# Depthwise convolution in paired 64x64 TensorE tiles, similarity products in 64-row tiles

## The reference, cut to what the change touches

An image has 56x56 = 3,136 positions of 64 channels. The first stage multiplies every position with every other (similarity, clipped at zero, squared) and applies the result to the projected image. The conformer block that follows has a depthwise convolution of 31 taps over the 3,136 tokens.

## Time and profile before

| what | value |
|---|---|
| median of 3 runs | 1026.86 us (1026.18 to 1028.16) |
| the profiled execution | 1027.23 us, span 1025.4 us on the slowest core (cores 1020.5 to 1025.4) |
| TensorE busy over the span | 936.2 us (91%) |
| VectorE, ScalarE, GpSimd busy | 703.9, 670.1, 165.6 us |
| similarity stage, 35 to 185 us | of 150.00 us TensorE 147.60, VectorE 101.19, ScalarE 77.37, GpSimd 53.88 |
| convolution, 768.5 to 797.8 us | of 29.30 us TensorE 29.24, VectorE 29.05, ScalarE 12.29, GpSimd 25.39 |
| after it, 797.8 to 813.0 us | of 15.20 us TensorE 0.03, VectorE 14.78; granted TensorE clock 0.61 |
| and 813.0 to 818.3 us | of 5.30 us TensorE 5.30; granted clock 0.51 |

### The profile page before, as it was taken

One profiled execution on the slowest core, in us unless ns is written; L12 is line 12 of the kernel. 1 busy time (PEld: TensorE's weight loads), 2 busy tenths in 40 slices (PEclk: granted clock), 3 DMA queues, 4 the chain that ended last, 5 costly groups with the idle time before them and its releaser, 6 DMA issues. The chain is left out here.

```text
span 1025.4 us, 14423 instructions; the slowest of 8 cores (1020.5 to 1025.4 us)
## 1 busy us (share of the span) xinstructions
PE 936.2 (91%) x5460; PEld 339.1 (33%) x5460; DVE 703.9 (69%) x932; ACT 670.1 (65%) x1286; POOL 165.6 (16%) x125
## 2 busy tenths in 40 slices
PE   4999999898598999999999999999999498899998
PEld 3444444443333222222222222222245244233333
DVE  3776666427698898887887888830159826877775
ACT  3645555776356667777777787789874187555564
POOL 0577000006000000000000000000108201233443
PEclk9999999998789799999999999999999699999999
DMA  7000000001700000000000000000000000000000
GB/s 197 1 1 1 1 1 1 0 1 30 159 1 1 1 1 1 1 2 1 1 1 1 2 1 1 1 1 1 1 0 1 0 1 1 1 6 10 6 6 10
DMA packets 10373, 11.59 MB, mean 11 GB/s; under 512 B 7904, under 2 KB 8736, under 8 KB 10144
## 3 DMA queue, kind: packets, MB, share of 16 engines
q1 hardware_dynamic: 9632, 8.41, 3.6%
q0 software_dynamic: 384, 1.61, 0.7%
q10 hardware_dynamic: 288, 0.66, 0.2%
HBM read 5.05 MB, written 0.80 MB: 6 GB/s over the span
## 5 line engine op out<-in xcount | busy, mean ns | idle before, releaser
L978 ACT ACTIVATE PR<-ps 128x512 f32<-128x512 f32 (+2 forms) x700 | 337.6, 545 | 111.2 <-PE ps L941 107.9
L696 DVE TENSOR_REDUCE pmx<-ps 128x2 f32<-128x896 f32 x343 | 357.4, 1088 | 65.6 <-PE ps L684 60.5
L941 PE MATMUL ps<-QB,KB 98*128 98x512 f16 (+2 forms) x700 | 197.5, 365 | 18.0 <-DMA KB<-G 8.5
L913 PE MATMUL ps<-PR,V 128*32 128x512 f32 (+2 forms) x1400 | 169.7, 559 | 0.0
L442 DVE TENSOR_TENSOR PR<-PR 128x784 f32<-128x784 f32 x100 | 99.8, 1040 | 49.4 <-ACT PR L532 49.4
L941 PEld LDWEIGHTS ps<-QB,KB 98*128 98x128 f16 x700 | 56.8, 98 | 224.8 <-ACT PR L978 159.9
L532 ACT ACTIVATE PR<-ps 128x784 f32<-128x784 f32 x100 | 77.4, 822 | 72.1 <-PE ps L407 72.1
L684 PE MATMUL ps<-G,hall 64*128 64x448 f16 x560 | 91.9, 363 | 9.9 <-DVE pmx L696 9.7
L1185 ACT ACTIVATE PR<-ps 128x448 f32<-128x448 f32 x112 | 61.0, 546 | 50.4 <-PE ps L1135 49.5
L1216 DVE TENSOR_TENSOR PR<-PR,ps 128x448 f32<-128x448 f32 x112 | 69.2, 620 | 33.2 <-ACT PR L1185 33.2
L1459 POOL TENSOR_SCALAR X<-X,par 128x392 f32<-128x392 f32 x4 | 5.1, 1285 | 478.7 <-POOLq L887 478.7
(11 more groups left out here) (219 smaller groups left out, 953.2 us busy)
## 6 DMA issues: line engine op xcount, KB each, us to landing
QB<-Z SPq DMA_DIRECT2D x8, 196.0 KB, 6.5
KB<-G SPq DMA_DIRECT2D x8, 196.0 KB, 8.5
KB<-in_w_e SPq DMA_DIRECT2D x2, 512.0 KB, 7.8
xt<-in_x SPq DMA_DIRECT2D x2, 392.0 KB, 7.2
KB<-XHL POOLq DMA_DIRECT2D x4, 196.0 KB, 6.5
QB<-XHL POOLq DMA_DIRECT2D x4, 196.0 KB, 8.9
out<-V SPq DMA_DIRECT2D x7, 112.0 KB, 2.0
tab<-in_tables ACTq DMA_DIRECT2D x1, 576.0 KB, 4.2
```

Of the source, the lines that this page charges most:

```text
L696: dve.tensor_reduce(pmx[:, 2 * n:2 * n + 2, kc:kc + 1], ps[:, 3 + 2 * (g % 2):5 + 2 * (g % 2), 0:QC], AX.X, ALU.max).then_inc(max_read[g % ...
L913: mm = pe.matmul(ps[32 * h:32 * h + 32, 7, 0:w], V[:, k, 32 * h:32 * h + 32], PR[:, k % PV_SLOTS, h, 0:w], start=(k == 0), stop=(k == KT - 1))
L941: pe.matmul(ps[:, score_bank(i, n), 0:AWIDTHS[i]], KB[0:MROW + 2, h, key0(j):key0(j) + 128], QB[0:MROW + 2, h, chunk(i)], start=True, stop ...
L978: act.activation(PR[:, j % PV_SLOTS, h, 0:AWIDTHS[i]], ps[:, score_bank(i, n), 0:AWIDTHS[i]], ACT.Exp).then_inc(exp_ready, 1)
```

```diff
-PE_TAPS, POOL_TAPS = 11, 7
+PE_TAPS = 20
-        dwdiag = sb("dwdiag", [128, PE_TAPS, 128])
+        dwdiag = sb("dwdiag", [128, PE_TAPS, C])
...
-        XK = QB[:, 0, :]
...
-        CI = prf[:, 0:HALF + 2 * PAD]
+        CI, CX = [prf[:, k * (HALF + 2 * PAD):(k + 1) * (HALF + 2 * PAD)] for k in range(2)]
+        SWAPS = [slice(CH * c + 2 * PAD if c else 0, CH * (c + 1) + 2 * PAD) for c in range(NCH)]
+        SWAP_PARTS = [c + 1 for c in range(NCH)]
-        TAPSUM, TAP = OS[:, 0:HALF], [OS[:, HALF:T], Z[:, :]]
...
-                for h in range(2):
-                    half = slice(HALF * h, HALF * (h + 1))
-                    dve.wait_ge(lo_ready, 2 * NCH)
-                    dve.tensor_copy(XK[0:64, half], XHL[0:64, 0, half]).then_inc(xk_ready, 1)
-                    dve.tensor_copy(XK[64:128, half], XHL[64:128, 1, half]).then_inc(xk_ready, 1)
...
@@ -402,14 +398,16 @@
                 i, j = divmod(n, KT)
                 pe.wait_ge(relu_ready, n + 1)
                 s = n % SIM_SLOTS
-                for h in range(2):
-                    for part in range(2):
-                        mm = pe.matmul(ps[:, 2 * s + h, 0:CH], XK[:, key0(j):key0(j) + 128],
-                                       XHL[:, part, ds(i * CH + HALF * h, CH)], start=(part == 0), stop=(part == 1))
+                terms = ((0, 0), (0, 1), (1, 0))
+                for t, (key_part, part) in enumerate(terms):
+                    for h in range(2):
+                        rows = slice(C * h, C * (h + 1))
+                        mm = pe.matmul(ps[:, 2 * s + h, 0:CH], XHL[rows, key_part, key0(j):key0(j) + 128],
+                                       XHL[rows, part, ds(i * CH + HALF * h, CH)], start=(t == 0), stop=(t == len(terms) - 1))
                 mm.then_inc(sim_ready, 1)
-                if KT - len(small) <= n < KT:
-                    pe_small_shift(pe, n - (KT - len(small)))
-                if n == KT - 1:
+                if n == SHIFT_AT:
+                    for k in range(len(small)):
+                        pe_small_shift(pe, k)
                     pe_shifts(pe)
 
...
+            SHIFT_AT = 13
...
                 for k in range(PE_TAPS):
-                    step(pool.tensor_scalar(dwdiag[:, k, :], tb("ident"), dw_sb[:, k:k + 1], None, ALU.mult))
+                    step(pool.tensor_scalar(dwdiag[:, k, :], tb("fold")[:, 0:C], dw_sb[:, k:k + 1], None, ALU.mult))
...
                     dve_square(dve, n)
-                    if n == KT - 1:
+                    if n == SHIFT_AT:
                         dve_shifts(dve)
...
+                def pe_pw2(c):
+                    pe.wait_ge(act_ready, c + 1)
+                    pe.matmul(ps[:, c, 0:CH], pw2_sb[:, :], Z[:, hcol(c)], start=True, stop=True).then_inc(pw2_ready, 1)
...
@@ -1258,12 +1261,23 @@
                 pe.wait_ge(halo_ready, 4)
                 pe.wait_ge(ci_ready, NCH)
                 for c in range(NCH):
-                    for k in range(PE_TAPS):
-                        mm = pe.matmul(ps[:, 4 + c, 0:CH], dwdiag[:, k, :], CI[:, CH * c + k:CH * (c + 1) + k], start=(k == 0), stop=(k == PE_TAPS - 1))
+                    pe.wait_ge(swap_ready, 2 * SWAP_PARTS[c])
+                    if c >= 2:
+                        pe.wait_ge(conv_ready, c - 1)
+                    for k in range(0, PE_TAPS, 2):
+                        for row in range(2):
+                            rows = slice(C * row, C * (row + 1))
+                            for swapped in range(2):
+                                out_half = 1 - row if swapped else row
+                                tap, src = k + swapped, CX if swapped else CI
+                                mm = pe.matmul(ps[C * out_half:C * (out_half + 1), 4 + 2 * (c % 2) + row, 0:CH], dwdiag[rows, tap, :],
+                                               src[rows, CH * c + tap:CH * (c + 1) + tap], start=(k == 0), stop=(k == PE_TAPS - 2))
                     mm.then_inc(pec_ready, 1)
-                for c in range(NCH):
-                    pe.wait_ge(act_ready, c + 1)
-                    pe.matmul(ps[:, c, 0:CH], pw2_sb[:, :], Z[:, hcol(c)], start=True, stop=True).then_inc(pw2_ready, 1)
+                    if c == 2:
+                        pe_pw2(0)
+                        pe_pw2(1)
+                pe_pw2(2)
+                pe_pw2(3)
 
                 pe_norm(pe, LN_FFN2, U, u_ready, CONV_U)
                 pe_norm(pe, LN_F2, Z, norm_ready, NCH * LN_FFN2, CS["ffn2"])
...
 
                 act.wait_ge(halo_ready, 4)
                 act.wait_ge(ci_ready, NCH)
-                for n in range(POOL_TAPS):
-                    k = PE_TAPS + n
-                    if n >= 3:
-                        act.wait_ge(pool_tap, n - 2)
-                    act.activation(TAP[n % 2] if n else TAPSUM, CI[:, k:k + HALF], ACT.Copy, scale=dw_sb[:, k:k + 1]).then_inc(tap_product, 1)
+                for cols in SWAPS:
+                    for row in range(2):
+                        act.activation(CX[C * row:C * (row + 1), cols], CI[C * (1 - row):C * (2 - row), cols], ACT.Copy).then_inc(swap_ready, 1)
                 for c in range(NCH):
                     act.wait_ge(conv_ready, c + 1)
                     act.activation(Z[:, hcol(c)], G[:, hcol(c)], ACT.Silu, bias=pc("bn_bias"), scale=pc("bn_scale")).then_inc(act_ready, 1)
...
                 dve.tensor_copy(CI[64:128, 0:PAD], CI[0:64, HALF:HALF + PAD]).then_inc(halo_ready, 1)
                 dve.wait_ge(halo_ready, 4)
 
-                k = PE_TAPS + POOL_TAPS
-                dve.tensor_scalar(G[:, :], CI[:, k:k + HALF], dw_sb[:, k:k + 1], None, ALU.mult).then_inc(tap_done, 1)
-                for k in range(PE_TAPS + POOL_TAPS + 1, TAPS):
-                    dve.wait_ge(tap_done, k - (PE_TAPS + POOL_TAPS))
-                    dve.scalar_tensor_tensor(G[:, :], CI[:, k:k + HALF], dw_sb[:, k:k + 1], G[:, :], ALU.mult, ALU.add).then_inc(tap_done, 1)
-                dve.wait_ge(tap_done, TAPS - PE_TAPS - POOL_TAPS)
-                dve.wait_ge(pool_tap, POOL_TAPS - 1)
-                for c in range(NCH):
-                    dve.tensor_tensor(G[:, hcol(c)], G[:, hcol(c)], TAPSUM[:, hcol(c)], ALU.add).then_inc(tap_done, 1)
+                DVE_TAPS = TAPS - PE_TAPS
+                ADD_FIRST_AFTER = DVE_TAPS // 2
+
+                def taps_done(pair, n):
+                    return 2 * DVE_TAPS * pair + 2 * (n + 1)
+
+                def tap(pair, n):
+                    k = PE_TAPS + n
+                    for c in (2 * pair, 2 * pair + 1):
+                        cols = slice(CH * c + k, CH * (c + 1) + k)
+                        if n == 0:
+                            dve.tensor_scalar(G[:, hcol(c)], CI[:, cols], dw_sb[:, k:k + 1], None, ALU.mult).then_inc(tap_done, 1)
+                        else:
+                            dve.wait_ge(tap_done, taps_done(pair, n - 1) - (c % 2 == 0))
+                            dve.scalar_tensor_tensor(G[:, hcol(c)], CI[:, cols], dw_sb[:, k:k + 1], G[:, hcol(c)], ALU.mult, ALU.add).then_inc(tap_done, 1)
+
+                def add_tensor_taps(c):
                     dve.wait_ge(pec_ready, c + 1)
-                    dve.wait_ge(tap_done, TAPS - PE_TAPS - POOL_TAPS + c + 1)
-                    dve.tensor_tensor(G[:, hcol(c)], ps[:, 4 + c, 0:CH], G[:, hcol(c)], ALU.add).then_inc(conv_ready, 1)
-                for c in range(NCH):
+                    dve.wait_ge(tap_done, taps_done(c // 2, DVE_TAPS - 1))
+                    dve.tensor_tensor(G[:, hcol(c)], ps[:, 4 + 2 * (c % 2), 0:CH], G[:, hcol(c)], ALU.add).then_inc(half_added, 1)
+                    dve.wait_ge(half_added, c + 1)
+                    dve.tensor_tensor(G[:, hcol(c)], ps[:, 5 + 2 * (c % 2), 0:CH], G[:, hcol(c)], ALU.add).then_inc(conv_ready, 1)
+
+                def add_pw2(c):
                     dve.wait_ge(pw2_ready, c + 1)
                     dve.scalar_tensor_tensor(U[:, hcol(c)], ps[:, c, 0:CH], pc("pw2_b"), U[:, hcol(c)], ALU.add, ALU.add).then_inc(u_ready, 1)
+
+                for n in range(DVE_TAPS):
+                    tap(0, n)
+                add_tensor_taps(0)
+                for n in range(DVE_TAPS):
+                    tap(1, n)
+                    if n == ADD_FIRST_AFTER:
+                        add_tensor_taps(1)
+                add_tensor_taps(2)
+                add_pw2(0)
+                add_pw2(1)
+                add_tensor_taps(3)
+                add_pw2(2)
+                add_pw2(3)
 
                 dve_norm(dve, LN_FFN2, Z)
                 dve_norm(dve, LN_F2, Z2, "cb_ffn2")
...
-
-                for n in range(1, POOL_TAPS):
-                    pool.wait_ge(tap_product, n + 1)
-                    if n >= 2:
-                        pool.wait_ge(pool_tap, n - 1)
-                    pool.tensor_tensor(TAPSUM, TAPSUM, TAP[n % 2], ALU.add).then_inc(pool_tap, 1)
-
```

More of the change, by code:

```diff
@@ L47 @@
 MSCALE = 256.0
-PE_TAPS, POOL_TAPS = 11, 7
+PE_TAPS = 20
+assert PE_TAPS % 2 == 0
 def key0(j):
@@ L176, in build @@
```

(6 more changed lines are left out.)

## The result

The changed kernel takes 1001.25 us (median of its undisturbed runs, 999.86 to 1002.45; in the others the cores of a die showed a lower clock, and these are left out). The ratio to the kernel before is 0.9744, 95% interval 0.9721 to 0.9767: some 26 us are gone. The profiled execution took 999.86 us, with a span of 997.8 us on its slowest core, core 6 as before.

The account below looks back on a forecast made before the run. TensorE was taken to bound the similarity stage, and VectorE's taps the convolution until the change makes TensorE its bound. 1026.9 - 11 (similarity) - 15 (convolution 13, clock some 2) = 1001 us, between 992 and 1014.

Parts of the forecast that it names:

- The saving of a pair of similarity steps: Similarity stage on TensorE: two steps' products take 1.21 us instead of 1.43, saving 0.22 us for two steps.
- Similarity, forecast 11 us: Similarity stage, bounded by TensorE: 0.22 us saved for two steps gives 11 us over fifty pairs.
- the experts' 64-row matmuls: Experts' stage: six 64-row matmuls of 448 columns take 0.69 us in pairs; scaled to 392 columns, twelve take 1.21 us.
- Convolution, forecast 13 us: Convolution: TensorE becomes the bound with 30 us of taps; last Silu ends near 803 instead of 816.35, 13 us earlier.
- 15% for weight loads: Convolution taps on TensorE: four side-by-side quarter matmuls take about 0.66 us, 0.76 with weight loads; 40 groups take 30 us.
- The fear that quarters on the same rows run only two at a time: Convolution: groups cost 1.33 us, taps 53 us; 1037 us if similarity pairs also gain nothing; slower by over 0.2%: 0.06.
- VectorE without GpSimd beside it: Convolution: without GpSimd, VectorE's 11 taps take about 21 us, near 26 with eight adds, so TensorE becomes the bound.
- The clock behind the convolution, forecast 2 us: pw2 and the norm behind it no longer run at a granted clock of 0.51: some 2 us more saved.
- The copies taken away ahead of the similarity stage: Ahead of similarity: the dropped copies were no longer last before this stage, so nothing was counted for them.

## Why the prediction came out

The time was forecast as 1001 us and is 1001.25. The two stages named became shorter, each by nearly the forecast amount. That the total fits to 0.3 us is luck in part. The saving of a pair of similarity steps was forecast a third too small, 5.5 us in the stage, and 4.6 us of cost that nobody had counted took most of that back; the convolution gained 1.6 us more than forecast, and the clock behind it some 1 us less.

**The cause.** Two stages became shorter: similarity by 11.9 us (152.23 to 140.37, median of the cores) and the convolution by 14.7 us (48.04 to 33.32). With the change in the similarity stage alone the kernel took 1015.89 us, 11.6 less than before by the ratio. The similarity part is the part product left out: with that product put back, in the same 64-row tiles, two steps take 2.90 us as in the kernel before and the whole kernel 1016.73 us. Half of the convolution's part is the quarter tiles: with full 128x128 diagonals (14 taps on TensorE, 17 on VectorE) and nothing on GpSimd the convolution took 40.9 us, 7.6 more than with quarters and 7.1 less than in the kernel before. In those 7.1 us are GpSimd's adds gone, the taps dealt out again and VectorE's work by chunk; what each of them brings was not measured.

**Similarity, forecast 11 us, measured 11.9: right in the sum, wrong in the step.** The prediction scaled the experts' 64-row matmuls to 1.21 us for two steps' products. They took 1.10. With the fourth product put back sixteen took 1.43 us, so a pair of 392 columns costs 0.165 us and some 0.11 us come on top, once for twelve in a row; the full-array form fits the same figures (1.43 for eight). The forecast doubled the experts' group of six, and with it such a share. So a pair of steps saves 0.33 us, not 0.22, and fifty pairs 16.5 us. What was not counted is what the new order costs. The ten small bias matmuls and the two shift matmuls, now issued together at step 13, take TensorE 3.1 us, and behind them the granted clock was 0.59 for 4.2 us. By the timeline of the changed kernel, the next second matmuls of two steps (those with the projected image) take 2.81 us to the start behind them instead of 1.47:

```profile
50.58 0.61 PE L455 MATMUL ps<-par,pw_sb 128*128 128x1 f32 x4
...
53.41 0.38 PE L461 MATMUL ps<-wv_sb,shift 64*96 64x128 f32 x2
53.72 2.88 PE L424 MATMUL ps<-PR,V 128*64 128x392 f32 x8
56.53 1.45 PE L405 MATMUL ps<-XHL 64*128 64x392 f16 x12
57.91 1.54 PE L424 MATMUL ps<-PR,V 128*64 128x392 f32 x8
```

From 50.58 to 57.91 us that is 7.33 us for one pair's work of 2.57, so 4.8 us. The clock's part is 1.6 us: on core 0 of the same execution it stayed at 1.00 behind the same block, and the same work took 5.71 us. It fell on the seven other cores; with the fourth product put back it fell on two of eight. What decides this is not shown. Spread out, the same small matmuls cost the kernel before about 2.1 us (five pairs at 3.15 instead of 2.90 us, and 0.8 for the two shift matmuls). These are lines of its timeline:

```profile
55.74 1.54 PE L426 MATMUL ps<-PR,V 128*64 128x392 f32 x8
...
57.88 0.28 PE L456 MATMUL ps<-par,pw_sb 128*128 128x1 f32 x2
58.02 0.82 PE L407 MATMUL ps<-XHL,QB 128*128 128x392 f16 x4
...
58.89 1.54 PE L426 MATMUL ps<-PR,V 128*64 128x392 f32 x8
```

Another 1.4 us went where GpSimd splits the experts' weights. One of VectorE's squares lasts 4.84 us beside it, where most take 0.97, in the kernel before as well. In the changed kernel TensorE waits 3.4 us there for VectorE, and the matmuls behind run at a granted 0.50:

```profile
66.08 10.99 DVE L441 TENSOR_TENSOR PR<-PR 128x784 f32<-128x784 f32 x6 [0.71 <-ACT PR L531]
...
68.89 4.67 POOL L500 TENSOR_TENSOR e_lo<-KB,e_hi 128x2048 f16<-128x2048 f32 x1
...
74.45 2.88 PE L424 MATMUL ps<-PR,V 128*64 128x392 f32 x8 [2.78 <-DVE PR L441]
```

From 65.61 to 78.52 us TensorE does three pairs' work of 7.7 us, which loses 5.2; before, from 65.19 to 76.15 us, two pairs of 3.15 and the shift matmuls, which lost 3.8. Over the kernels measured this loss lies between 3.8 and 7.0 us. That leaves about half a microsecond of the 16.5 not accounted for.

Spreading the small matmuls over ten steps kept the clock at 1.00 and still gave 1001.40 us, since each then cost 0.36 us among 64-row tiles: the step from a small one to the next matmul is 0.31 us there, 0.14 among full-array ones. The Trainium skill (TensorEngine Tiling (Array Packing), Key Properties) says that changing the tiling mode drains TensorE. The trace agrees in the direction, but how much of the 0.36 us is the change of mode is not shown: ten small ones in a row, all full-array, took 2.32 us, 0.23 each.

**Convolution, forecast 13 us, measured 14.7: a term was too dear and another was missing.** The forecast let a group of four quarter matmuls take 0.66 us plus 15% for weight loads, a share that no row gave. The 15% did not come: the weights of four records are loaded every 0.33 us, so a group of eight records takes 0.66 us, the time of one full-array tap, and holds two taps. This is the timeline of the weight loads of the changed kernel:

```profile
758.34 0.28 PEld L1273 LDWEIGHTS ps<-PR,dwdiag 64*64 64x64 f32 x4 [0.37 <-issue]
759.00 0.28 PEld L1273 LDWEIGHTS ps<-PR,dwdiag 64*64 64x64 f32 x4 [0.37 <-issue]
...
762.61 0.16 PEld L1273 LDWEIGHTS ps<-PR,dwdiag 64*64 64x64 f32 x4 [0.17 <-issue]
762.93 0.16 PEld L1273 LDWEIGHTS ps<-PR,dwdiag 64*64 64x64 f32 x4 [0.17 <-issue]
```

The first two lines show the missing term: until 760.30 us four records take 0.65 us. The granted clock of that stretch is 0.50, the lower of the two levels, after TensorE had waited 3.00 us for the exchanged copies. Such a group takes twice as long, which costs some 1.65 us (3.3 us at half the clock). In all the taps took 28.3 us, where 30 were forecast. These are the two stretches in the windows view (length in us; busy us of TensorE, its weight loads, VectorE, ScalarE, GpSimd; granted clock; DMA share; GB/s):

```profile
757.00:760.30 3.30, 3.29 (x21) 1.44 (x25) 3.30 (x8) 3.16 (x7) 0.00 (x0) 0.50 0.00 0
760.30:778.50 18.20, 18.20 (x224) 8.92 (x216) 18.03 (x35) 2.61 (x3) 0.00 (x0) 1.00 0.01 2
```

The fear that quarters on the same rows run only two at a time, which would have made the kernel slower, is settled by the same lines: with two at a time a group would take 1.3 us at the full clock. The Trainium skill (TensorEngine Tiling (Array Packing), Key Properties) says that different tiles can load weights and multiply in parallel. The trace agrees, with two taps in 0.66 us.

**VectorE without GpSimd beside it: the bound was right, the size too small.** The forecast was that VectorE's taps no longer set the end, with 21 us for 11 taps and 26 with eight adds. By the timeline they took 23.3 us, and 27.8 with the adds: a tap now takes 0.54 us a chunk, 2.2 for four, where one over four chunks took 1.86 us alone and 4.98 us while GpSimd added. The Trainium skill (SBUF — State Buffer, Who interferes with whom) says that a VectorE instruction with two SBUF inputs contends with a GpSimd instruction that reads SBUF. The 4.98 us agree with that. TensorE is the bound even so: in its last chunk VectorE waits 3.59 us for it.

**The clock behind the convolution, forecast 2 us: half of it came, and on the slowest core it was lost again.** The next norm starts 0.82 us after the last Silu's end, not 1.93 (818.28 against 816.35 before), since pw2 no longer runs at half clock (granted 0.51 before): 1.1 us. But on core 6 everything behind the convolution takes 209.0 us, as before (209.1): in the routing, TensorE's clock fell earlier. The granted clock was 0.67 from 840.2 to 846.0 us, in the same work before 0.88 (868.9 to 874.0 us). On four other cores it stayed at 1.00, and their last part took 206.7 or 206.8 us; on the remaining three it fell too, and it took 208.7 or 208.8. What decides this wasn't tried.

**The copies taken away ahead of the similarity stage: right, nothing.** Its first matmul starts at 34.89 us, before at 35.25.

## What to carry to other kernels

Count columns that stream through the array, not matmuls. Here sixteen 64-row matmuls in pairs took the 1.43 us of eight full-array ones, so such tiles gain only when there is work to leave out; and 64x64 quarters did two taps in the 0.66 us of one, for a weight that leaves half of a 128x128 array at zero. When a sum of several stages comes out right, take each stage's difference from the trace all the same; here an error of 5.5 us in one term was hidden by 4.6 us that nobody had counted. Look at what an engine's work costs its neighbour: six taps on VectorE took 4.98 us instead of 1.86 beside GpSimd's adds, 18.7 us in all. Without those adds, and with the taps dealt out again, the convolution lost 7.1 us with no quarter tiles at all; what the adds alone were worth was not measured.

## What the runs showed of the hardware

- TensorE's clock at the start of the convolution's taps, two cases. With full diagonals on TensorE it had waited 1.74 us, and the 84 records ran in 27.93 us, 0.33 us each, at a granted 1.00 from the start, on all eight cores. With quarters it had waited 3.00 us, and the first 3.3 us were granted 0.50 to 0.56 on all eight cores. The two also differ in the form of the tiles.
- A block of ten matmuls of one column each and two of 256 and 128 columns leaves TensorE busy by the profile (3.20 of 3.20 us from 50.5 to 53.7 us, at a granted 1.00), and yet the granted clock of the 4.2 us behind it was 0.59 on the slowest core. It fell on seven of the eight cores; on the other one the same work took 1.6 us less. With the same small matmuls spread over ten steps it fell on none.
- A one-column full-array f32 matmul costs 0.36 us in the middle of 64-row tiles, 0.23 us in a row of its kind and about 0.13 us among full-array f16 ones.
- A VectorE square of 784 columns took 0.97 us in the median of the stage and 4.84 us beside a GpSimd subtraction of 4.67 us; a VectorE tap of 1,568 columns took 1.86 us alone and 4.98 us beside GpSimd's adds.
